# A graph attention kernel whose linear stages run as two passes, with batch norm and PReLU on transposes

**Trace summary.** One profiled execution on the slowest core, in us unless ns is written; L12 is line 12 of the kernel. 1 busy time (PEld: TensorE's weight loads), 2 busy tenths in 40 slices (PEclk: granted clock), 3 DMA queues, 4 the chain that ended last, 5 costly groups with the idle time before them and its releaser, 6 DMA issues.

```text
span 3752.2 us, 89886 instructions
## 1 busy us (share of the span) xinstructions
PE 3256.2 (87%) x16822; PEld 2611.1 (70%) x16823; DVE 2704.5 (72%) x9076; ACT 2666.2 (71%) x8154; POOL 1947.2 (52%) x1958
## 2 busy tenths in 40 slices
PE   3899999999999998796999999999999724599993
PEld 2788888888888887575777777777776524366662
DVE  4488888888888887785888888888888797112112
ACT  1399999999999997535999999999998523121210
POOL 1176666666666663035777777777774025211110
PEclk9999999999999999998999999999999855799997
DMA  5265555555555553006666666666664453121215
GB/s 133 72 146 136 136 136 136 136 136 136 136 136 136 136 136 80 11 0 169 155 151 153 151 151 152 152 151 152 151 152 102 85 139 90 54 87 64 75 54 147
DMA packets 306981, 450.94 MB, mean 120 GB/s; under 512 B 53204, under 2 KB 244869, under 8 KB 306922
## 3 DMA queue, kind: packets, MB, share of 16 engines
q0 software_dynamic: 94336, 247.57, 26.1%
q1 hardware_dynamic: 212586, 202.75, 22.7%
HBM read 399.95 MB, written 49.87 MB: 120 GB/s over the span
## 4 chain that ended last, share of the span: by engine, by line
PE 50%; issue 17%; DVE 16%; DVEq 6%; ACT 4%; SPq 3%; DMA 2%; POOL 1%; ACTq 1%; POOLq 0%
PE ps L919 12%; PE ps L885 9%; PE ps L1015 6%; PE ps L1005 6%; DVE zs L1305 4%; PE ps L864 4%; PE ps L899 3%; PE ps L895 3%; PE ps L907 2%; PE ps L926 2%; DVE zs L1288 2%; DVEq L1248 2%; PE ps L839 1%; DVE nlog L1288 1%; ACT ST L747 1%
## 5 line engine op out<-in xcount | busy, mean ns | idle before, releaser
L635 POOL DMA_INDIRECT xj<-xl_table,src_step x1760 | 1727.4, 981 | 736.7 <-issue 418.0
L919 PE MATMUL ps<-XR,ST 128*128 x3520 | 956.6, 394 | 98.8 <-ACT ST L747 70.5
L885 PE MATMUL ps<-xj,Es 128*125 128x258 f32 x3520 | 917.6, 383 | 4.5 <-ACT Es L717 2.1
L1288 DVE CUSTOM_DVE_ANT_0 zs<-zs,att_relu 128x256 f32<-128x256 f32 x1760 | 782.1, 481 | 9.6 <-ACT zs L711 4.3
L919 PEld LDWEIGHTS ps<-XR,ST 128*128 128x128 f32 x3520 | 600.8, 190 | 246.7 <-issue 199.1
L885 PEld LDWEIGHTS ps<-xj,Es 128*125 128x125 f32 x3520 | 621.3, 188 | 103.6 <-DVE HD L1263 22.7
L1305 DVE TENSOR_TENSOR zs<-xj,ps 128x514 f32<-128x514 f32 x880 | 602.2, 684 | 69.9 <-PE ps L919 57.7
L1263 DVE SCALAR_TENSOR_TENSOR HD<-HD,resc,ps 125x258 f32 x880 | 423.4, 481 | 266.1 <-PE ps L885 194.8
L711 ACT ACTIVATE zs<-zs 128x512 f32<-128x512 f32 x880 | 545.7, 620 | 27.1 <-issue 13.1
L724 ACT ACTIVATE mpos<-dst_b,node_off 125x256 f32<-125x256 f32 x880 | 438.9, 499 | 30.6 <-DMA ST<-ea_rows 30.4
L1279 DVE CUSTOM_DVE_ANT_0 mk<-mpos,ps,old_min 125x256 f32<-125x256 f32 x880 | 419.9, 477 | 46.4 <-issue 17.9
(11 more groups left out here) (243 smaller groups left out, 4010.8 us busy)
## 6 DMA issues: line engine op xcount, KB each, us to landing
dst_b<-dst_rows SPq DMA_DIRECT2D x880, 128.0 KB
xj<-xl_table,src_step POOLq DMA_INDIRECT x1760
XR<-in_L_ffn_w SPq DMA_DIRECT2D x16, 1024.0 KB, 7.8
ST<-ea_rows SPq DMA_DIRECT2D x880, 2.0 KB
xl_table<-XL SPq DMA_DIRECT2D x10, 1128.8 KB
tok_buf<-mpos SPq DMA_DIRECT2D x1, 7869.0 KB
XR<-tok_buf SPq DMA_DIRECT2D x8, 903.0 KB
y_tok<-mpos SPq DMA_DIRECT2D x1, 6144.0 KB
```

The source lines that it names most:

```text
L635: g.indirect_dma_start(xj[:, s, u, :], None, xl_table[l], bass.IndirectOffsetOnAxis(src_step[:, u, k:k + 1], 0)).then_inc(s_xj[s], 16)
L885: mm = t.matmul(ps[0:PB, 6, 0:WT], Es[:, s, u, :], xj[:, r, u, :], start=u == 0, stop=u == G - 1)
L919: mm = t.matmul(ps[:, 2 * s + u, 0:W], ST[:, r, u * P:(u + 1) * P], XR[:, bass.ds(blocks[j], 1), :].rearrange("p o w -> p (o w)"), start=T ...
L1288: return v.tensor_tensor_reduce(zs[:, s, u, 0:D], zs[:, s, u, 0:D], att_relu[:, :], 1.0, zs[:, s, u, D:W], ALU.mult, ALU.add, nlog[:, r, u ...
```

**Timings so far.**

- median of 3 runs: 3752.55 us (3752.45 to 3755.05)
- profiled execution, its time: 3754.45 us
- profiled execution, its span: 3752.2 us
- TensorE busy: 3256.2 us, 87%
- TensorE weight load busy: 2611.1 us, 70%
- VectorE busy: 2704.5 us, 72%
- ScalarE busy: 2666.2 us, 71%
- GpSimd busy: 1947.2 us, 52%
- mean granted clock of TensorE: 0.949

**Reference program.**

```python
x = x + gnn(layernorm(x), [src, dst], edge_attr_2, ...)      # this stage holds the change
x = x + ffn(layernorm(x)[None], ...)[0]                      # 8 experts, top 1

def _gatv2(x, src, dst, eattr, Wl, Wr, We, att, b, n):
    xl = x @ Wl
    xr = x @ Wr
    ee = eattr @ We
    xj = xl[src]
    h = jax.nn.leaky_relu(xj + xr[dst] + ee, SLOPE)
    logits = h @ att
    m = jax.ops.segment_max(logits, dst, n)
    ex = jnp.exp(logits - m[dst])
    denom = jax.ops.segment_sum(ex, dst, n)
    alpha = ex / denom[dst]
    out = jax.ops.segment_sum(xj * alpha[:, None], dst, n)
    return out + b

def _bn_train(x, g, b):
    mu = jnp.mean(x, axis=0)
    var = jnp.var(x, axis=0)
    return (x - mu) * jax.lax.rsqrt(var + EPS) * g + b

def _prelu(x, a):
    return jnp.where(x >= 0, x, a * x)

# gnn: self loops are added to the edges, then
residual = x
h = _gatv2(x, src, dst, eattr, Wl1, Wr1, We1, att1, b1, n)
h = _prelu(_bn_train(h, g1, beta1), a1)
h = _gatv2(h, src, dst, eattr, Wl2, Wr2, We2, att2, b2, n)
h = _bn_train(h, g2, beta2)
return _prelu(residual + h, a2)
```

**Modification.** The linear stage of each layer becomes two passes over the 50 blocks. In the first, a block is transposed and multiplied by the left weights alone; the transposed block is kept in the place of its features in H. In the second, the kept blocks are multiplied by the right weights. In layer 1, TensorE transposes two blocks of raw features, and ScalarE applies batch norm on the transposes, with the scale and the offset as a column for each partition: once as relu(s h + b) and once as relu(-(s h + b)), into two places. VectorE joins the two to the PReLU, and also copies the left products to XL; GpSimd's copies to a staging buffer are gone. The scale and offset rows are turned into columns by four transposes ahead of the stage. GpSimd clears HD after it has issued the gathers of the first eight steps, chunk by chunk as the second pass is done with the transposes, and VectorE waits for the clears at its first accumulation. The loads of the bias, scale and offset rows now stand behind the stores of the table. The passes are written out instead of looped on TensorE, and on ScalarE and VectorE in layer 1.

```diff
--- before.py
+++ after.py
...
@@ -164,7 +163,11 @@
         ETs = sb("ETs", [P, 2, TE])
         Es = sb("Es", [P, 2, G, PB])
         staged = mk
-        hT = Es
+        hT = H[:, :, 0:2 * PB]
+        hT_neg = mpos[:, :, 0:2 * PB].rearrange("p (s c) (b n) -> p s c b n", s=2, b=2)
+        bn_col = sb("bn_col", [P, 4])
+        bn_neg = sb("bn_neg", [P, 4])
+        neg_slope = sb("neg_slope", [P, 1])
         Srow = sb("Srow", [P, 2, G, P])
         nlog = sb("nlog", [P, 4, G])
         old_min = sb("old_min", [P, 4])
...
@@ -391,11 +399,8 @@
         STEP_LINKS = 5
         SORT_LINKS = 2 + SC
 
-        def blocks_by_chunk(engine, l):
-
-            if l:
-                yield from periods(engine, NB, 2, 1)
-                return
+        def blocks_by_chunk(engine):
+
             for c in range(CH):
                 for j in range(2):
                     yield c * CB + j, j
@@ -461,11 +466,6 @@
                 sp.wait_ge(s_wext, l + 1)
                 for j in range(2):
                     sp.dma_start(XR[PB + j:PB + j + 1, :, :], WeB[0:1, j:j + 1, :].to_broadcast([1, NB, W])).then_inc(s_we, 16)
-                if l:
-                    sp.wait_ge(s_feat, NB // 2)
-                for i, v in enumerate((b_d, g_d, beta_d)):
-                    sp.dma_start(rows[:, i, :], v.partition_broadcast(P)).then_inc(s_rows, 16)
-                sp.dma_start(slope[:, :], a_d.partition_broadcast(P)).then_inc(s_rows, 16)
                 if l == 0:
                     sp.dma_start(src_rows[0:KF * P, :].rearrange("(k q) e -> q k e", q=P), src_f[:, 0:KF, :]).then_inc(s_src_out, 16)
                     sp.dma_start(src_rows[KF * P:, :], src_f[0:LASTK, KF, :]).then_inc(s_src_out, 16)
@@ -476,6 +476,12 @@
                     sp.wait_ge(s_xl, NB * l + CB * (c + 1))
                     for a, b_ in PARTS:
                         sp.dma_start(xl_v[a:b_, c * CB:(c + 1) * CB], XL[a:b_, c * CB:(c + 1) * CB]).then_inc(s_table, 16)
+
+                if l:
+                    sp.wait_ge(s_bn_col, 1)
+                for i, v in enumerate((b_d, g_d, beta_d)):
+                    sp.dma_start(rows[:, i, :], v.partition_broadcast(P)).then_inc(s_rows, 16)
+                sp.dma_start(slope[:, :], a_d.partition_broadcast(P)).then_inc(s_rows, 16)
 
                 sp.wait_ge(s_edges_out, 16 * 6)
                 sp.wait_ge(s_stairs, 1)
@@ -597,14 +603,6 @@
                                          edge_slot[0:PB, :], None).then_inc(s_sort_put, 16)
 
 
-            def slot_free(k, done, first):
-                if not isinstance(k, int) or k >= 2 or first:
-                    pool.wait_ge(done, first + k - 1)
-                    pool.sem_inc(s_tick)
-
-            def staged_copy(feats, k, j):
-                g.tensor_copy(staged[0:PB, j:j + 1, :], feats[0:PB, bass.ds(k, 1), :]).then_inc(s_staged, 1)
-
             pool.wait_ge(s_src_out, 32)
             pool.wait_ge(s_step_row, 1)
             for c in range(SG):
@@ -614,21 +612,15 @@
 
             for l in range(2):
                 base = l * STEPS
-                for c in range(CH):
-                    if l:
-                        with pool.Fori(0, CB // 2) as turn:
-                            pool.wait_ge(s_feat, turn + (c * (CB // 2) + 1))
-                            for j in range(2):
-                                slot_free(turn * 2 + (c * CB + j), s_tp, NB)
-                                staged_copy(H, turn * 2 + (c * CB + j), j)
-                    pool.wait_ge(s_staged, l * NB + (c + 1) * CB)
-
-                    g.memset(chunk(HD[0:PB], c), 0.0).then_inc(s_cleared, 1)
                 pool.wait_ge(s_step_idx, 1)
                 pool.wait_ge(s_table, 32 * CH * (l + 1))
                 pool.wait_ge(s_we, 16 + 32 * (l + 1))
                 for k in range(STEPS):
                     s = k % XJ
+                    if k == XJ:
+                        for c in range(CH):
+                            pool.wait_ge(s_lin_r, NB * l + CB * (c + 1))
+                            g.memset(chunk(HD[0:PB], c), 0.0).then_inc(s_cleared, 1)
                     if l or k >= XJ:
                         pool.wait_ge(s_agg, base + k - XJ + 1)
                     for u in range(G):
@@ -679,20 +671,32 @@
                     act.wait_ge(s_consts, 1)
                     a.activation(XL[0:PB, :, W:WT], ones[0:PB, 0:NB].unsqueeze(2), ACT.Copy).then_inc(s_one, 1)
 
-                for k, j in blocks_by_chunk(act, l):
-                    if l == 0 and j == 0 and isinstance(k, int) and 0 < k < NB:
+                for k, j in blocks_by_chunk(act) if l == 0 else ():
+                    if j == 0 and isinstance(k, int) and 0 < k < NB:
                         root(ln_rstd, k // CB, k // CB + 1)
                     if live(k, 0, NB):
                         s = j % 2
-                        act.wait_ge(s_tp, l * NB + k + 1)
-                        if reused(k, 0, 2) or l:
-                            act.wait_ge(s_lin, l * NB + k - 1)
-                        a.activation(hT[:, s, :, :], ps[:, 4 + s, 0:2 * PB].rearrange("p (c n) -> p c n", c=2), ACT.Copy).then_inc(s_hT, 1)
+                        act.wait_ge(s_tp, k + 1)
+                        act.sem_inc(s_tick)
+                        a.activation(hT[:, bass.ds(k, 1), :], ps[:, 4 + s:5 + s, 0:2 * PB], ACT.Copy).then_inc(s_hT, 1)
                     if live(k, 1, NB):
                         s = (j - 1) % 2
-                        act.wait_ge(s_lin, l * NB + k)
+                        act.wait_ge(s_lin, k)
                         act.sem_inc(s_tick)
-                        a.activation(XL[0:PB, bass.ds(k - 1, 1), 0:W], ps[0:PB, 2 * s:2 * s + 1, 0:W], ACT.Copy).then_inc(s_xl, 1)
+                        a.activation(XL[0:PB, bass.ds(k - 1, 1), 0:W], ps[0:PB, s:s + 1, 0:W], ACT.Copy).then_inc(s_xl, 1)
+
+                if l:
+                    act.wait_ge(s_bn_col, 1)
+                    for p in range(NB // 2):
+                        s = p % 2
+                        act.wait_ge(s_bn_tp, p + 1)
+                        if p >= 2:
+                            act.wait_ge(s_bn_x, p - 1)
+                        for c in range(2):
+                            copied = ps[:, 4 + s, 2 * c * PB:2 * (c + 1) * PB].rearrange("p (b n) -> p b n", b=2)
+                            a.activation(hT[:, 2 * p:2 * p + 2, c * PB:(c + 1) * PB], copied, ACT.Relu, bias=bn_col[:, 2 + c:3 + c], scale=bn_col[:, c:c + 1])
+                            ins = a.activation(hT_neg[:, s, c, :, :], copied, ACT.Relu, bias=bn_neg[:, 2 + c:3 + c], scale=bn_neg[:, c:c + 1])
+                        ins.then_inc(s_bn_h, 1)
 
                 act.wait_ge(s_stairs, 1)
                 act.wait_ge(s_state, l + 1)
@@ -838,31 +842,48 @@
 
                 return t.matmul(ps[:, 0, 0:D], ones[0:PB, :], srcv[0:PB, bass.ds(b_, 1), 0:D], **flags)
 
-            def transposed(j, done):
-                for c in range(2):
-                    mm = t.transpose(ps[:, 4 + j % 2, c * PB:(c + 1) * PB],
-                                     staged[0:PB, j % 2, c * P:(c + 1) * P], ident[0:PB, 0:PB])
-                mm.then_inc(done, 1)
-
             for l in range(2):
                 base = l * STEPS
+                if l:
+                    pe.wait_ge(s_bn, 1)
+                    for i, row in enumerate((scale_row, rows[:, 2, :])):
+                        for c in range(2):
+                            mm = t.transpose(ps[:, 6, (2 * i + c) * P:(2 * i + c + 1) * P], row[:, c * P:(c + 1) * P], ident[:, :])
+                    mm.then_inc(s_bn_T, 1)
                 pe.wait_ge(s_wext, l + 1)
-                for k, j in periods(pe, NB, 2, 1):
-                    if live(k, 0, NB):
-                        if reused(k, 0, 2) or l:
-                            pe.wait_ge(s_hT, l * NB + k - 1)
-                        pe.wait_ge(s_staged, l * NB + k + 1)
-                        transposed(j, s_tp)
-                    if live(k, 1, NB):
-                        s = (j - 1) % 2
-                        pe.wait_ge(s_hT, l * NB + k)
-                        if reused(k, 1, 2) or l:
-                            pe.wait_ge(s_xl, l * NB + k - 2)
-                            pe.wait_ge(s_xr, l * NB + k - 2)
-                        for h in range(2):
+                def left_product(k):
+                    for c in range(2):
+                        mm = t.matmul(ps[0:PB, k % 2, 0:W], hT[:, k, c * PB:(c + 1) * PB], Wlr[:, c, 0:W], start=c == 0, stop=c == 1)
+                    mm.then_inc(s_lin, 1)
+
+                if l == 0:
+                    for k in range(NB + 1):
+                        if k < NB:
+                            if k >= 2:
+                                pe.wait_ge(s_hT, k - 1)
+                            pe.wait_ge(s_staged, k + 1)
                             for c in range(2):
-                                mm = t.matmul(ps[0:PB, 2 * s + h, 0:W], hT[:, s, c, :], Wlr[:, c, h * W:(h + 1) * W], start=c == 0, stop=c == 1)
```

(98 more changed lines are left out.)

**Predicted.** TensorE was taken to bound the linear stage, with a hole behind it in each layer. Savings of 16 us in layer 1, 5 in layer 0 and 4 from clock and ready gathers made 25, giving 3727 us (3713 to 3740, 8 in 10).

**After the run.** Faster: a run takes 0.95% less time than it did.

The changed kernel takes 3717.66 us (median of 4 runs, 3715.41 to 3724.55) against 3753.8 us for the kernel before on the same chip (median of 4 runs, one more than in the table of the profile before); the ratio is 0.9905, 95% interval 0.9893 to 0.9917. The profiled execution spans 3715.1 us, against 3752.2 us.

A forecast was written before the change was run, and what follows sets the result against it.

The forecast's parts named there:

- the late table: Layer 1, behind the linear stage: a 32 us hole, the whole table stored only then, its stores behind a wait for features.
- layer 1's gain: Layer 1, scale row to edge loop: first message sum at 1712 us against 1728, 16 us less.
- the right products that fill the hole: Layer 1, behind the stores of the table: 50 right products of 0.87 us, 44 us, fill the hole.
- 2.7 us a pair: Layer 1's left pass: TensorE waits every second turn for VectorE's copy behind the next pair's PReLU; 67 us in all.
- ScalarE's operation: Layer 1's left pass: four ScalarE operations of 0.38 us for a pair of blocks, 1.5 us.
- GpSimd's clears: Ahead of the edge loop: GpSimd's clears hide behind the right products, so they add no time.
- Layer 0: Layer 0's linear stage: 58 us left, 44 right and 6 of head against some 113, 5 us less.
- Full clock at the loop's head: Start of both edge loops: TensorE enters at full clock (0.63 in the hole before) with eight gathers ready, 4 us less.
- The other side: Both linear stages: unrolled code and the ScalarE-VectorE chain cost 33 + 22 us, giving 3782 us; slower had chance 0.04.

**Why the prediction was right, and where its sum was not.**

The change made the kernel 1% faster, 3717.66 us against a forecast of 3727, within the forecast range of 3713 to 3740. The forecast said 25 us less, and 36 were measured. It read the late table rightly. But it gave layer 1's gain to the wrong part of the change, made the two passes there 4 us too cheap and expected a full clock that did not come; and a source worth 12 us was not in it. The two linear stages with the heads of their loops saved 22 us where it had 25, and the rest came from loops that it had left as they were. So the total owes part of its nearness to luck.

**The main cause: a table that was stored too late.** This is the largest single part, 14 of the 36 us. Before the change, layer 1 stored its whole table only after the last product. The stores stood behind loads which waited for the last features, and TensorE then waited 23.3 us. In the changed kernel the stores run beneath the products and the wait is 2.7 us; from the scale row to the first accumulation of layer 1 it is 138.2 us instead of 152.0. The forecast gave the gain to the right products that fill the hole. With nothing but the four loads moved behind the stores, the kernel before took 137.9 us for the same stretch, with a wait of 12.8 us, and 3739.11 us in all against 3756.22 on that chip. So the order of the queue alone is enough for all that the stage of layer 1 gained. The two passes and the normalisation on ScalarE added nothing to it: with the moved loads alone the products took 105.4 us and the wait behind them 12.8, in the changed kernel 116.0 and 2.7.

**Why two passes add nothing in layer 1.** They leave little wait behind the last product, but make one inside the left pass. The forecast said 2.7 us a pair, 67 us for 25 pairs, because VectorE copies a product only behind the next pair's PReLU. That alternation is in the trace as described: TensorE waits for VectorE's copy in every second pair. It measured 2.87 us a pair and 72 us. The term was too small. ScalarE's operation was priced at 0.38 us, from a copy of the same shape; with a scale and a bias per partition its records are 0.56 us long and start 0.45 us apart, which makes 1.8 us for four instead of 1.5, and VectorE waited 31.3 us for them in the left pass. That this is what lengthened the pair is argued from the rows; no run changed ScalarE's time alone. Layer 1's first message sum therefore came 12.0 us earlier against the scale row, where 16 were forecast. With both products made in one pass, and the clears ahead of the gathers, the products took 99.1 us instead of 116.0 for the two passes, the first message sum came 14 us behind the last of them, and the first accumulation came 131.4 us behind the scale row instead of 138.2: one pass with its stores in time is 6.8 us better there, by one trace of each. That kernel took 3713.38 us against 3753.54 before, a ratio of 0.9889 against 0.9905 of the changed one; as the intervals overlap, a gain over the changed kernel as a whole is not shown.

**GpSimd's clears: right for two passes alone.** The forecast had them hidden behind the right products, and in the changed kernel they are: the last one starts as the last right product ends, at 1695.0 us, takes 2.3 us, and the first accumulation starts at 1709.6 us. The order of gathers and clears holds only while the table is early. With one pass in layer 1 and the clears still behind sixteen gathers, the first accumulation waited 16.0 us for them, and the kernel spanned 3726.1 us against 3711.6 with the clears first.

**Layer 0.** The forecast was 5 us; the first message sum came 7.5 us earlier (187.2 to 179.7 us), of which 2.1 us are an earlier start. The start differs by as much between traces of the same front, so those 2.1 us are not shown to be the change's. From the first product to the first accumulation it is 125.3 us instead of 131.2, and 132.1 us with the moved loads alone, so here the rest of the change pays. No run takes that rest apart: the two passes, the gathers now issued ahead of the clears, and the unrolled code came together. The stage was misread at its front: it began at 66.6 us, not at 75, and its left pass took 66 us, not 58. The two errors cancel, and that the sum of this stage came near is luck.

**Full clock at the loop's head: this step failed.** The forecast gave 4 us for TensorE entering both loops at full clock with eight gathers ready. In the changed kernel TensorE was busy for 43.97 of 44 us in layer 1's right pass, at a granted clock of 1.00, which is the 2.4 GHz level. It then waited 2.7 us for ScalarE, ran for 1.2 us at 0.99, and then the clock fell to 0.50, the 1.2 GHz level, for 10.2 us. From the first message sum to the first accumulation the mean granted clock of layer 1 was 0.53, against 0.66 in the kernel before, and in layer 0 it was 0.66 against 0.85: lower in the changed kernel, not full. That stretch still became shorter, by 0.5 us in layer 0 and 1.8 us in layer 1, 2.3 us together. The gathers that are ready may be the reason, which no run tests apart. The Trainium skill, "TensorE: Matmul & The Clock Gate", section "HAM oscillation — how this bites in real kernels", describes bursts of matmuls that run at the lower clock because a wait for data ahead of each has taken the clock down. This trace agrees in kind, though here the burst had begun at the full clock before it fell. The wait of 2.7 us itself stands between VectorE and ScalarE: ScalarE, idle for 48.1 us, begins its part of the loop only when VectorE has signalled that its last right product is copied.

**What was not in the sum: where TensorE's code lies.** The edge loops became 12 us shorter though nothing in them changed, 8.7 us of it in layer 0, where a turn of 8 steps took 23.21 us instead of 23.37. With 1005 instructions that never run put into the kernel before, near the start of its TensorE code and counted so that this loop lay as far from the program's start as in the changed kernel, its turn took 23.20 us and the kernel 3745.89 us against 3756.22. With 1043 such instructions in the changed kernel, which put the loop 2048 instructions behind its place in the kernel before, the turn went back to 23.37 us and the kernel to 3729.94 us, 0.9927 of the kernel before instead of the changed kernel's 0.9905. The eight gathers that run ahead, or any other state at the loop's start, can't be the reason, since neither pair of kernels differs in them. The change moved that code because it writes its passes out in place of loops. The Trainium skill, "Runtime: NRT & Kernel Launch", section "Instruction fetch mechanics", says that an engine's instructions are fetched in blocks of 256 and that crossing from one to the next is mostly hidden. The turn's length came back at a distance of 2048, a multiple of 256. But in 1000 us of this loop, 43 turns, each of the four traces has five packets that carry instructions, so no block is fetched in every turn, and the 0.16 us of a turn is not such a fetch. The place of the code is shown as the cause; the mechanism stays open.

**Open.** Layer 1's turn went from 21.005 to 20.948 us (3.2 us in all) and kept its kernel's value when dead code was added, so it has another reason, which no run told. ScalarE is the busiest engine of that loop (670 of 700 us between 2000 and 2700 us), and its code for layer 1 was written out too; no run moved that code alone. The rest behind the loops varied from 857.5 to 862.8 us among the seven traces; the 2.9 us that the change seems to save there are within that.

**The other side.** Slower was to come from a left pair of 4 us and a block of 1.6 us in layer 0, through unrolled code and the chain of ScalarE and VectorE. The pair took 2.87 us and the block 1.3 us (66 us for 50). Unrolled code, which was feared, was what shortened layer 0's loop, by its length and by chance.

**What to carry to other kernels.**

Before a stage is restructured to fill a hole, look at what the queue that ends the hole was waiting for: here four loads in front of the stores held them, and moving those gave all of the gain in one of the two stages. Where GpSimd does two jobs in one order, check that order again whenever the input of one of them moves in time. When a loop that was not touched changes its time by the same amount in each turn, test the place of its code with instructions that never run before giving the gain to the change.

**What the hardware showed that I had not expected.**

The same TensorE loop, with the same instructions, took 23.37 or 23.20 us a turn depending only on how much code stands ahead of it: 0.7% of the loop, 8.3 to 8.9 us of the kernel, without a packet of instructions more in the loop. And 44 us of unbroken matmuls at full clock did not carry through a pause of 2.7 us: 1.2 us after TensorE had gone on, the granted clock fell to 0.50 for 10.2 us.
